# Query tokens read transposed from memory and normalised on GpSimd, without their transposes on TensorE

## What was changed

The kernel gets a second copy of its tokens, `x_t`, with features on partitions, laid out before the launch. The moments are still taken by VectorE. SyncE stores means and inverse deviations of a unit to a small DRAM tensor `spread` (4-byte elements) and loads them back broadcast to all partitions. GpSimd subtracts and multiplies on the transposed tokens (`centre`, `scale`), ScalarE and VectorE split the result (`scaled_part`). The transposes of units 0 and 1 and VectorE's normalising of them are gone. The spread values lie in the room of down-weight piece 1, which is therefore loaded last. The second unit's tokens use the same buffer `raw` as the first's. Those of the later normalisation (2 and 3) stay as they were.

```diff
-    ring = kv_order + [("mask flag",)] + [("z", 0, j) for j in range(TILES)] + [("q", 0, e) for e in range(DC)]
-    ring += [("z", 1, j) for j in range(TILES)] + [("q", 1, e) for e in range(DC)] + [("weight flag",)]
+    ring = kv_order + [("mask flag",)] + [("q", u, e) for u in range(UNITS) for e in range(DC)] + [("weight flag",)]
...
+            means, scales = ([mask_rows[:, MASK_T * S + (2 * u + n) * NT:MASK_T * S + (2 * u + n + 1) * NT] for u in range(UNITS)]
+                             for n in range(2))
+            spread_in = [mask_rows[:, MASK_T * S + 2 * u * NT:MASK_T * S + 2 * (u + 1) * NT] for u in range(UNITS)]
...
-        DOWN_ORDER = [1, 2, 0]
+        DOWN_ORDER = [2, 0, 1]
...
@@ SyncE
+            def load_x_t(u):
+                sp.dma_start(raw[:, :, :], x_t[:, u * NT:(u + 1) * NT].rearrange("(c p) n -> p c n", p=P)).then_inc(x_t_loaded[u], 16)
+
+            sp.wait_ge(first_split, 3 * DC)
+            load_x_t(0)
             for m in range(MASK_SLOTS, MASK_LOADS):
                 sp.wait_ge(mask_checked, m - MASK_SLOTS + 1)
                 load_mask(m)
+
+            def spread_moments(u):
+
+                for n in range(2):
+                    if n == 0:
+                        sp.wait_ge(ln_step, 2 * u + 2)
+                    else:
+                        sp.wait_ge(rstd_done, u + 1)
+                    sp.dma_start(spread[u:u + 1, n * NT:(n + 1) * NT].rearrange("o (j p) -> p (o j)", p=P), moments[u][:, :, n],
+                                 allow_slow_non_contiguous=True).then_inc(moments_out[u], 16)
+                sp.wait_ge(moments_out[u], 32)
+                sp.wait_ge(mask_checked, 2)
+                sp.dma_start(spread_in[u], spread[u:u + 1, :].to_broadcast([P, 2 * NT])).then_inc(spread_loaded[u], 16)
+
+            spread_moments(0)
+            spread_moments(1)
+            sp.wait_ge(scaled_split, DC)
+            load_x_t(1)
...
@@ GpSimd
+            def load_down(n):
+                pool.wait_ge(mask_checked, MASK_LOADS if n + MASK_SLOTS < MASK_LOADS else n + 1)
+                pool.dma_start(ffn_down[:, n * DOWN_C:(n + 1) * DOWN_C, :],
+                               wd_t[n * DOWN_C * P:(n + 1) * DOWN_C * P, :].rearrange("(c p) n -> p c n", p=P)) \
+                    .then_inc(down_loaded[n], 16)
+
+            def centre(u):
+                pool.wait_ge(spread_loaded[u], 16)
+                pool.wait_ge(x_t_loaded[u], 16)
+                for c in range(DC):
+                    pool.tensor_tensor(raw[:, c, :], raw[:, c, :], means[u], ALU.subtract).then_inc(centred, 1)
+
+            def scale(u):
+                for c in range(DC):
+                    pool.wait_ge(centred, u * DC + c + 1)
+                    pool.tensor_tensor(raw[:, c, :], raw[:, c, :], scales[u], ALU.mult).then_inc(scaled, 1)
...
             for n in gate_up_order[:len(EARLY)]:
                 load_gate_up(n)
-            for n in DOWN_ORDER:
-                pool.wait_ge(mask_checked, MASK_LOADS if n + MASK_SLOTS < MASK_LOADS else n + 1)
...
+            load_down(2)
+            centre(0)
+            load_down(0)
             pool.wait_ge(group_ready, ready_count(("v", KT - 1)))
             for n in gate_up_order[len(EARLY):]:
                 load_gate_up(n)
+            scale(0)
+            centre(1)
+            scale(1)
+            pool.wait_ge(scaled, UNITS * DC)
+            load_down(1)
...
@@ ScalarE
+            def scaled_part(u, c):
+                act.wait_ge(scaled, u * DC + c + 1)
+                if u:
+                    act.wait_ge(group_ready, ready_count(("q", u - 1, DC - 1)))
+                nc.scalar.activation(z_hi[:, c, :], raw[:, c, :], copy).then_inc(scaled_hi, 1)
...
-            for j in range(TILES):
-                z_part(0, j)
+            for c in range(DC):
+                scaled_part(0, c)
...
-                for j in range(TILES):
-                    z_part(1, j)
+                for c in range(DC):
+                    scaled_part(1, c)
...
@@ VectorE
+            def scaled_part(u, c):
+                dve.wait_ge(scaled_hi, u * DC + c + 1)
+                nc.vector.tensor_tensor(z_lo[:, c, :], raw[:, c, :], z_hi[:, c, :].bitcast(f32), ALU.subtract).then_inc(scaled_split, 1)
...
-            for j in range(TILES):
-                normalise(0, j)
+            invert(0)
...
-            check_down(1)
+            invert(1)
+            check_down(2)
             kv_lo_part(7)
-            check_down(2)
...
-            for j in range(TILES):
-                z_part(0, j)
+            for c in range(DC):
+                scaled_part(0, c)
...
-            for j in range(TILES):
-                normalise(1, j)
+            check_down(0)
             for e in range(DC):
                 query(0, e)
                 check_gate_up(e)
-            check_down(0)
+            check_down(1)
 
             def attention(masked):
-                for j in range(TILES):
-                    z_part(1, j)
+                for c in range(DC):
+                    scaled_part(1, c)
...
@@ TensorE
-                    if e in (0, 1):
-                        turn(u + 1, 2 * e)
-                        turn(u + 1, 2 * e + 1)
+                    if u == 1 and e in (0, 1):
+                        turn(2, 2 * e)
+                        turn(2, 2 * e + 1)
...
-            turn(0, 0)
-            turn(0, 1)
             meet(KT - 3)
-            turn(0, 2)
-            turn(0, 3)
             meet(KT - 2)
             meet(KT - 1)
-            pe.wait_ge(split_done, ready_count(("z", 0, TILES - 1)))
+            pe.wait_ge(scaled_split, DC)
...
-                pe.wait_ge(split_done, ready_count(("z", 1, TILES - 1)))
+                pe.wait_ge(scaled_split, 2 * DC)
...
+                 "x_t": np.ascontiguousarray(x[b].T),
```

More of the change, by code:

```diff
@@ L16, with build @@
 CORES = 8
-def build(nc, x, first_in, second_in, mask_t, w_v, b_kv, wg_t, wu_t, wd_t, constants, out):
+def build(nc, x, x_t, spread, first_in, second_in, mask_t, w_v, b_kv, wg_t, wu_t, wd_t, constants, out):
     f32, f32r, i32 = mybir.dt.float32, mybir.dt.float32r, mybir.dt.int32
@@ L157, in build @@
         x_loaded = [sem(f"x_loaded{t}") for t in range(KT)]
+        x_t_loaded, moments_out, spread_loaded = ([sem(f"{n}{u}") for u in range(UNITS)] for n in ("x_t_loaded", "moments_out", "spread_loaded"))
+        centred, scaled, scaled_hi, scaled_split = (sem(n) for n in ("centred", "scaled", "scaled_hi", "scaled_split"))
         mask_loaded = [sem(f"mask_loaded{m}") for m in range(MASK_LOADS)]
@@ L408, in _ @@
                 load_gate_up(n)
-            for n in DOWN_ORDER:
-                pool.wait_ge(mask_checked, MASK_LOADS if n + MASK_SLOTS < MASK_LOADS else n + 1)
-                pool.dma_start(ffn_down[:, n * DOWN_C:(n + 1) * DOWN_C, :],
-                               wd_t[n * DOWN_C * P:(n + 1) * DOWN_C * P, :].rearrange("(c p) n -> p c n", p=P)) \
-                    .then_inc(down_loaded[n], 16)
+            load_down(2)
+            centre(0)
+            load_down(0)
             pool.wait_ge(group_ready, ready_count(("v", KT - 1)))
@@ L712, in norm_scale @@
                 dve.wait_ge(ln_step, 2 * ln + 1)
+                if ln >= UNITS:
+                    dve.wait_ge(moments_out[b], 32)
                 for j in range(TILES):
@@ L715, in norm_scale, with invert @@
                 last.then_inc(ln_step, 1)
+            def invert(ln):
+                mv = moments[ln % UNITS]
+                dve.wait_ge(std_done, ln + 1)
+                nc.vector.reciprocal(mv[:, :, 1], mv[:, :, 1]).then_inc(rstd_done, 1)
+            def scaled_part(u, c):
+                dve.wait_ge(scaled_hi, u * DC + c + 1)
+                nc.vector.tensor_tensor(z_lo[:, c, :], raw[:, c, :], z_hi[:, c, :].bitcast(f32), ALU.subtract).then_inc(scaled_split, 1)
             def normalise(ln, j):
@@ L719, in normalise @@
                 if j == 0:
-                    dve.wait_ge(std_done, ln + 1)
-                    nc.vector.reciprocal(mv[:, :, 1], mv[:, :, 1]).then_inc(rstd_done, 1)
+                    invert(ln)
                     dve.wait_ge(rstd_done, ln + 1)
-                if ln:
+                if ln > UNITS:
                     dve.wait_ge(group_ready, ready_count(("z", ln - 1, j)))
@@ L1063, in turn @@
                 dst = free_bank(("z", ln, j))
-                pe.wait_ge(z_ready, ln * TILES + j + 1)
+                pe.wait_ge(z_ready, (ln - UNITS) * TILES + j + 1)
                 for c in range(DC):
@@ L1187, in turn_z3 @@
                     pe.wait_ge(half_full if j % 2 else half_silu, j // 2 + 1)
-                    pe.wait_ge(z_ready, 3 * TILES + j + 1)
+                    pe.wait_ge(z_ready, TILES + j + 1)
                     for c in range(DC):
@@ L1322 @@
     out = nc.dram_tensor("out_dram", x.shape[1:], mybir.dt.float32, kind="ExternalOutput").ap()
```

(3 more changed lines are left out.)

## The computation

```python
x = x + tanh(g_xattn) * xattn(layernorm(x), ctx, ctx, mask)
x = x + tanh(g_ffn) * ffn(layernorm(x))
# xattn, per element (1024 tokens, 512 features, all float32):
qp = relu(q @ Wq + bias_q); kp = relu(k @ Wk + bias_k); vp = relu(v @ Wv + bias_v)
scores = relu(qp @ kp.T)
out = relu((scores / sqrt(512) + mask) @ vp)
# ffn, weights int32 of -127..127, hidden 1536:
out = (silu(x @ wg) * (x @ wu)) @ wd
# layernorm: (x - mean) / sqrt(var + 1e-5) over the 512 features
```

## Baseline

| | |
|---|---|
| Time, median of 3 runs | 250.22 us (249.98 to 270.31) |
| The profiled execution's own time | 250.47 us |
| Its span, slowest core | 248.7 us (cores 245.9 to 248.7) |
| PE busy | 240.8 us, 97% |
| DVE busy | 166.2 us, 67% |
| ACT busy | 115.3 us, 46% |
| POOL busy | 60.2 us, 24% |
| Chain that ended last | PE 96%, DMA 2% |

### One profiled run, no edit

The page is one execution under the profiler, slowest core; times in us unless marked ns, Lnnn a source line. Parts: engine busy times, 40 slices in busy tenths (PEclk is TensorE's granted clock), DMA queues, the critical chain, the costliest instruction groups (busy, mean ns, idle before and its releaser), DMA issues.

```text
span 248.7 us, 3047 instructions; the slowest of 8 cores (245.9 to 248.7 us)
## 1 busy us (share of the span) xinstructions
PE 240.8 (97%) x1100; PEld 199.7 (80%) x1100; DVE 166.2 (67%) x265; ACT 115.3 (46%) x198; POOL 60.2 (24%) x77
## 2 busy tenths in 40 slices
PE   1999999999999999999999999999999999999995
PEld 0788888888888888888888888888888888888885
DVE  1664697647957899994492989788898799123111
ACT  3466255741415433452574597567577576000000
POOL 0208002016000000009970000757869200000000
DMA  5999996998994000000000000000000990004121
GB/s 136 302 387 324 294 325 197 255 312 159 293 348 149 3 5 0 0 3 1 7 3 1 0 3 0 1 0 3 0 0 0 223 286 1 0 3 169 42 81 45
DMA packets 9944, 27.11 MB, mean 109 GB/s; under 512 B 816, under 2 KB 1072, under 8 KB 9920
## 3 DMA queue, kind: packets, MB, share of 16 engines
q0 software_dynamic: 4512, 13.18, 19.4%
q1 hardware_dynamic: 5408, 13.63, 17.2%
HBM read 24.71 MB, written 2.10 MB: 108 GB/s over the span
## 4 chain that ended last, share of the span: by engine, by line
PE 96%; DMA 2%; DVE 0%; SPq 0%; issue 0%
PE banks L1175 8%; PE banks L1176 8%; PE acc L1175 7%; PE acc L1176 7%; PE acc L1018 6%; PE acc L1020 6%; PE acc L1019 6%; PE banks L1018 6%; PE banks L1019 6%; PE banks L1020 6%; PE banks L1253 4%; PE banks L1252 4%; PE acc L1253 3%; PE acc L1252 3%; PE banks L1066 2%; PE banks L1113 2%
## 5 line engine op out<-in xcount | busy, mean ns | idle before, releaser
L423 POOL TENSOR_TENSOR query_w<-gate_up 128x256 fp32r<-128x256 f32 x6 | 6.7, 1126 | 80.0 <-PE banks L1072 49.5
L1253 PE MATMUL banks<-gate_up,value_hidden 128*128 128x512 f32 x48 | 18.7, 389 | 0.0
L470 ACT ACTIVATE key_query<-staged 128x512 fp32r<-128x512 f32 x8 | 4.9, 632 | 19.2 <-PE acc L1020 14.0
L689 DVE TENSOR_REDUCE small<-gate_up 128x1 f32<-128x1536 f32 x8 | 13.8, 1740 | 0.0
L881 DVE SCALAR_TENSOR_TENSOR rows<-acc,small,rows 128x512 f32<-128x512 f32 (+1 forms) x4 | 2.7, 685 | 15.6 <-PE acc L1253 13.5
L1018 PE MATMUL acc<-shared,key_query 128*128 128x512 f32 x32 | 13.0, 405 | 0.0
L474 ACT ACTIVATE turned<-banks 128x512 fp32r<-128x512 f32 x12 | 6.5, 596 | 13.6 <-PE banks L1066 13.6
L1018 PE MATMUL acc<-value_hidden,key_query 128*128 128x512 f32 x32 | 12.6, 395 | 0.0
L1175 PE MATMUL acc<-turned,gate_up 128*128 128x512 f32 x32 | 12.6, 392 | 0.0
L1020 PE MATMUL acc<-shared,key_query 128*128 128x512 f32 x32 | 12.5, 392 | 0.0
L1020 PE MATMUL acc<-value_hidden,key_query 128*128 128x512 f32 x32 | 12.5, 390 | 0.0
(11 more groups left out here) (202 smaller groups left out, 721.2 us busy)
## 6 DMA issues: line engine op xcount, KB each, us to landing
mask_rows<-mask_t_dram SPq DMA_DIRECT2D x4, 1024.0 KB, 9.5
gate_up<-wu_t_dram POOLq DMA_DIRECT2D x4, 768.0 KB, 13.0
ffn_down<-wd_t_dram POOLq DMA_DIRECT2D x3, 1024.0 KB, 8.3
gate_up<-wg_t_dram POOLq DMA_DIRECT2D x4, 768.0 KB, 11.6
gate_up<-wd_t_dram POOLq DMA_DIRECT2D x4, 768.0 KB, 10.0
rows<-second_in_dram SPq DMA_DIRECT2D x4, 512.0 KB, 7.0
rows<-x_dram SPq DMA_DIRECT2D x8, 256.0 KB, 13.1
out_dram<-rows SPq DMA_DIRECT2D x7, 256.0 KB, 2.1
```

The costliest lines, as they stand in the source:

```text
L423: pool.tensor_tensor(s1[w], a21[w], a22[w], ALU.add).then_inc(sums_ready, 1)
L689: nc.vector.tensor_reduce(weight_max[:, DOWN_LOADS + i:DOWN_LOADS + i + 1], gate_up_piece(gate_up_order[i])[1].bitcast(f32), AX.X, ALU.max ...
L1253: last = mm(tile[:, :], hid_lo(b, c)[:, cols], down_again[c], start=False, stop=(c == HC - 1))
```

## Forecast, written ahead of the run

The prediction took TensorE, busy for 97% of the span, to bound the kernel. It summed 250.2 us before, 2.6 us loss by the later second attention and 1 us for stores and broadcast to 253.8, and predicted 254.0 us, range 250.5 to 259.0.

## Timing with the edit

| | before | after |
|---|---|---|
| Time, median | 250.14 us (249.75 to 270.31, 6 runs) | 298.33 us (295.11 to 314.07, 6 runs) |
| Ratio | | 1.189, 95% interval 1.185 to 1.192 |
| Profiled span, slowest core | 248.7 us | 296.2 us |
| PE busy | 240.8 us, 97% | 243.8 us, 82% |
| POOL busy | 60.2 us | 81.6 us |

A forecast was written before the change was run, and what follows sets the result against it.

The forecast's parts named there:

- a term that was put at 1 us: Two small-element stores of moments and the broadcast back, unpriced by any row, could delay the first unit: 1 us added.
- the first unit's tokens parted into high and low parts by 72 us: VectorE's own order ends the first unit's split at 72 us at the earliest; only then can the second unit's tokens load.
- The load of the second unit's tokens: Load of 1 MB after the first unit's split: about 6.7 us, landing at 79 us or later.
- 3.4 us earlier: TensorE, without the transposes, would want the second unit's low parts at 100.1 - 3.4 = 96.7 us, so it waits some 4 us.
- VectorE's 12.7 us of work behind the low parts: VectorE's work up to the second query's first low part; TensorE's second attention then starts at 113.7 us, against 111.1 before.
- The serial order: Second unit's chain: token load, GpSimd, last down-weight load, VectorE's check, low parts; from 72 us to 101 us.
- GpSimd's 10 us: GpSimd centres and scales the second unit's tokens, eight operations at 1.26 us, ending at 89 us.
- the weight load's 6 to 7 us: Last down-weight load, 1 MB, issued only after GpSimd's operations: 6 to 7 us, ending at 96 us.
- the last check: VectorE checks the last down-weight load (2.3 us) before making the second unit's four low parts (2.7 us), done at 101 us.
- The strongest case on the other side: Two loads land in 4 us each, the split ends at 96 us, most of the 3.5 us is kept: 247.5 us.
- the transposes put at 3.5 us: Removing 32 transposes from TensorE's stream: about 3.5 us, 1.7 before the first query stage and 1.7 in the first attention.

## Looking back

### Why the prediction was wrong

The forecast was 254.0 us with 259.0 us as the upper end, within 2% as the likeliest; the kernel took 298.3 us, 19% slower. That it would be slower was right. The reasons given for it carry only a part of the loss: most of it comes from a term that was put at 1 us.

**The main cause, which the prediction passed over.** It gave the stores of means and inverse deviations and the broadcast back, for which no row had a price, 1 us together, and had the first unit's tokens parted into high and low parts by 72 us. In the changed kernel that was done at 104.6 us. With the stores left out the changed kernel took 264.8 us, so they are worth 33.5 of the 48.2 us; put alone into the kernel before, where nothing reads them, they cost 40.7 us (250.15 to 290.8 us). They cost in two ways. The stored values reach memory late: 18 to 33 us after issue, and the first unit's normalisation stands behind them for 31.75 us. And while they drain, other queues' transfers nearly stop: with the stores added to the kernel before, 0.21 MB were moved from 44 to 62 us instead of 4.32 MB. The cause is the layout of the destination: the same 4-byte elements, as many, written 512 bytes apart instead of side by side, cost nothing (253.68 beside 253.61 us). Side by side as 128 elements of 32 bytes a unit they land in 3.5 us at the median, and the changed kernel takes 273.2 us. The page "DMA: Bandwidth & Descriptors" of the Trainium skill, section Specifications, says that transfers under 512 bytes make the DMA engine read, modify and write. These runs agree that small writes can be dear (25.3 us at the median for 2 KB); but those spaced by 512 bytes are under 512 bytes as well and were not (9.8 us, with no effect on the time). That the engine's reading and writing back is the mechanism is not shown; a memory that takes writes to one stretch one by one would fit as well.

**The step that was mis-sized.** The load of the second unit's tokens was put at 6.7 us, from a load of 1 MB that was the only one on its queue. Without the stores it took 17.1 us, since six weight loads of 768 KB had been issued ahead of it; with these put behind it, it took 6.5 us, and the loss fell from 14.7 to 7.1 us. The row was read for its bytes and not for its neighbours: in the kernel before the weight loads keep the engines busy to about 77 us, right across the 72 us at which the load was to be issued. The rest did not go away, because the cost of company moved on: GpSimd had to issue the six loads before its own operations (3.7 us), and the last weight load, now beside them, took 8.9 us instead of 6.1 us.

**Two steps that were wrong at a smaller cost.** The prediction let TensorE, rid of 32 transposes, ask for the second unit 3.4 us earlier. Without the stores it began the first unit's queries 2.3 us earlier, then stood for 2.7 us at the branch of the program ahead of the first attention, and was ready for the second unit 1.0 us earlier. No core of the kernel before pauses there, and what holds TensorE is not known. The prediction also let the second attention begin when VectorE's 12.7 us of work behind the low parts were done. They did take 12.7 us (111.9 to 124.55 us without the stores), but TensorE was still busy with the second unit's queries until 125.4 us. These took it 13.4 us instead of 10.9 us, as its granted clock was 0.58 in the first 6 us behind the wait. The forecast had no term for that.

**The steps that held.** The serial order came out piece by piece: token load, GpSimd, last weight load, its check, then the low parts. Without the stores GpSimd's 10 us were 10.0 us, and the weight load's 6 to 7 us were 6.1 us. With the stores in 32-byte elements, moving the last check behind the low parts gained 6.2 us.

**The strongest case on the other side**, two loads in 4 us each and 247.5 us, never came near: none of the runs had the load of the second unit's tokens in under 6.5 us.

**A lesser part.** Behind its long waits TensorE ran at 1.2 instead of 2.4 GHz for a while: in the changed kernel the granted clock was 0.50 for 3.2 us behind the wait of 19.4 us, and 0.92 to 0.95 over the whole, instead of 1.0. Its busy time rose from 240.8 to 243.8 us with 32 transposes fewer. As an estimate, with the transposes put at 3.5 us by the rows of the kernel before, some 6.5 us go to slower matmuls.

### What to carry to other kernels

- Before a small result is sent through memory, look at how it lies there. Neighbouring 4-byte elements, 8 KB in all, cost a kernel 40.7 us even though nothing read them; spaced by 512 bytes they cost none. A transfer that has no row to price it is not a 1 us term: it is the term to bound first.
- The time of a load is that of its company. Take it from a row with the same neighbours in the queues, or look at what is in flight when it is issued. Reordering the queue hands the cost to the next load as well.
- Before a slow operation is blamed for a wait, see whether the waiting engine needs its result, and which of the two ends first.

### What the runs showed of the hardware

- The DMA engines' busy share does not show the cost of the neighbouring 4-byte stores when they are alone. In the changed kernel the second unit's two stores were issued at 78.3 and 78.8 us, and the load that waits for them could be issued only at 97.6 us. All their packets are on record by 83 us. DMA traffic from 82 to 90 us, and from 90 to 97.5 us:

```profile
DMA  8992000000000000000000000000000000000000
...
q1 hardware_dynamic: 1087, 0.07, 9.4%
```

```profile
DMA  0000000000000000000000000000000000000000
```

  For more than ten microseconds the engines look idle and the stores have not landed. When other transfers run at the same time, it is those that look slow and busy.
- One VectorE operation with two inputs in on-chip memory was held for 10.53 us, over eight GpSimd operations and not only the one in progress; over the eight cores of that run it was 8.9 to 11.5 us, each time until 0.5 to 0.6 us behind the last of the eight. In the kernel without the stores another took 4.15 us while GpSimd ran four, and ended 1.1 us before they did, so the hold does not always last for the whole run. The page "SBUF — State Buffer" of the Trainium skill, section Who interferes with whom, says that such an operation contends with a GpSimd operation that reads the same memory, and that the later one is fully blocked. The trace agrees that VectorE stood while GpSimd worked, and shows the block lasting through operations that GpSimd began afterwards. That it is the later one that is blocked is not borne out: VectorE's operation is on record from 84.07 us, the first of GpSimd's from 84.10 us.
- GpSimd's operation with a strided second input took 1.5 to 1.9 us, against 1.25 us with a plain one.
